# A compressed-interaction network on one core: the prologue in another order, and one product on GpSimd

## The chip, the cores and the metric

One NeuronCore of a Trainium2 chip runs the whole program. The metric is the device time of one execution in microseconds. All arithmetic is in float32.

## What is computed

The reference takes 512 samples of 39 fields with 64 features. Each of three layers makes H, the fields times a 64x64 matrix, and contracts it with the fields and the previous layer's result. Only sums over the features of each layer reach the output.

```
X0 = feature_emb                      # (512, 39, 64)
X = X0
for gw, gb, cw, cb in layers:         # three layers, 64 units each
    H = einsum('bhd,de->bhe', X0, gw) + gb
    Xn = einsum('bhd,bmd,ohm->bod', H, X, cw) + cb[None, :, None]
    pools.append(Xn.sum(axis=-1))
    X = Xn
y = concatenate(pools, axis=-1) @ fcW.T + fcb
```

## The kernel before, in words

Since the output is linear in the third layer's sum, the kernel folds the third layer's weights with the final ones into a vector per unit (`w3`), and that with the second layer's weights `cw2` into a matrix C'. The result of a sample is then two contractions over pairs of fields: A, with the first layer's weights `c1`, which gives x1, and B, with C' (`c2`), which gives a second 64-unit row that is multiplied with x1 and summed.

The 512 samples are 32 pairs of two sides with 8 samples each, so a side has N = 512 columns. A pair goes through seven **units**: A0, A1 and A2 (layer A, j = 0 to 2), B0, B1 and B2 (layer B), and L, a small tile with the products of fields that do not fit into the other six. The order of the units of every pair is the tuple `UNITS`: A0, A1, L, A2, B0, B1, B2. `u` counts units over all pairs.

What a unit needs, engine by engine:

- TensorE, `make_h(m, r)` (L282): H of pair m in two rounds r, from `x0t_sb` and `gw_sb` into two PSUM banks, `hbanks` (banks 4 and 5). VectorE takes them off with `take_h` (L445, L448) into `h_sb`, and ScalarE stores H to DRAM with `store_h` (L386).
- TensorE, `spread_h(u)` (L304): a matmul with a selection matrix `sel` spreads rows of `h_sb` over 128 partitions, into the banks of unit u. Two units are spread ahead of their contraction (`AHEAD`).
- ScalarE, `copy_h(u)` (L404), copies one side for GpSimd. VectorE, `multiply(u)` (L476), multiplies the spread H with tiles of fields for side 0 and a part of side 1, and GpSimd (L551) does the rest of side 1. The products lie in one of three buffers `prod`.
- TensorE, `contract(u)` (L336; L324 for L): the products times the weights, accumulated in bank 6 (A) or 7 (B).

The tiles of fields are 128 partitions of 16 KB: `x0rep` from the input for A (`load_a`, a(m) below), `h3rep` from the stored H for B (`load_b`, b(m)). Both are double buffered by the parity of the pair. L has small tiles of its own, `left_h` and `left_x` (`load_left`, left(m)). `x0t_sb` has batches of two pairs, q = m // 2 (`load_x0t`, x0t(q)): x0t(0) serves pairs 0 and 1, x0t(1) serves pairs 2 and 3.

SyncE issues every load and the two stores that are not H, in an order written out by hand at L212 to L247, and then one round of the loop at L249 for each pair. All go through one DMA queue (q1). ScalarE's stores of H have another (q10).

The prologue makes the weights of B. VectorE multiplies `cw3` by the final weights (L502), sums (L504) and copies into `w3` (L505, L507). TensorE's `make_weights` (L347) makes C' in five chunks of up to 512 columns into banks 0 to 3 and 7, and a column v (L348) into bank 7. ScalarE copies the chunks out (L420) and counts them in `cp_copied`; SyncE stores them to DRAM (`cp_scratch`, L235) and loads them back in another layout as `c2` (L242 to L246, the semaphore `c2_loaded`). `cw3`, `cw2` and a row of ones that is stored beside H (L225) lie in the buffers `prod` before the products do; the copied chunks lie in the second buffer of `h3rep`, where b(1) goes later.

TensorE's program in the prologue is written out at L360 to L367: H of pair 0, the weights, H of pair 1, the spreads of units 0 and 1. In the loop over the units H of pair n+2 is made at the pair's first and third unit (`ROUND_AT`). So H of pair 2 stands ahead of the first contraction, and it is the first that reads x0t(1).

Of the kernel before, what the change touches and what calls it, by code (L numbers as in the profile page):

```python
# [44 lines left out]
ROUND_AT = (0, 2)  # L45
# [7 lines left out]
def kind(u):  # L53
    return UNITS[u % NU]


def counts(per_unit):

    total, out = 0, []
    for u in range(TOTAL):  # L60
        total += per_unit[u % NU]
        out.append(total)
    return out


SIDE1_COUNT = counts([int(own > 0) for own in OWN1])
MAIN_COUNT = counts([int(layer != "L") for layer, _ in UNITS])
LEFT_COUNT = counts([int(layer == "L") for layer, _ in UNITS])


def cin_kernel(nc, x0t, x0p, gw, c1_in, cw2, cw3, fc3_row, cols, rows, sel_in, h_dram, cp_dram, out):
    with ExitStack() as ctx:
# [101 lines left out]
        def first_use(u):  # L174
            return u % NU in (0, AT_L, FIRST_B)
# [4 lines left out]
        def _(sp):  # L180
# [35 lines left out]
            sp.dma_start(fc3_sb[:, :], fc3_row[0:1, :].to_broadcast([O, O])).then_inc(small_in, 16)  # L216
# [3 lines left out]
            sp.dma_start(sel.rearrange("p j c -> p (j c)"), sel_in[:, :]).then_inc(sel_loaded, 16)  # L220
            load_a(0)
# [15 lines left out]
            sp.wait_ge(h_stored[1], 32)  # L237
            load_left(1)
# [13 lines left out]
            for n in range(PAIRS - 2):  # L252
# [9 lines left out]
                load_left(m)  # L262
                after_unit(n * NU + NU - 1)
                load_b(m)
# [7 lines left out]
        def _(pe):  # L272
            def make_h(m, r):
# [33 lines left out]
            def contract(u):  # L307
# [5 lines left out]
                if layer == "A" and j == 0 and n:  # L313
                    pe.wait_ge(x1_taken, n)
                pe.wait_ge(side0_done, u + 1)
                if layer == "L":
                    if n == 0:
                        pe.wait_ge(c2_loaded, 96)
                    else:
                        pe.wait_ge(z_taken, n)  # L320
                    for which, to in enumerate("AB"):
                        here = slice(LEFT_AT[which], LEFT_AT[which] + LEFT_H * LEFT_K[which])
                        for side in range(2):
                            last = nc.tensor.matmul(acc[to][side * O:(side + 1) * O, :], c_left[here, :], buf[here, side, 0, :],  # L324
                                                    start=(to == "B"), stop=False)
                    last.then_inc(contracted, 1)
                    return
                own = OWN1[k]
# [286 lines left out]
```

## Time and profile before

| what | value |
|---|---|
| three runs, median (lowest to highest) | 1047.84 us (1045.71 to 1049.37) |
| the profiled execution's own time | 1047.56 us |
| its span, first to last instruction | 1045.6 us |
| busy: TensorE, VectorE, GpSimd, ScalarE | 94%, 66%, 67%, 16% of the span |
| DMA | 171 MB, 164 GB/s on the mean |

An engine's share of busy time is a mean over the whole span. The page's forty slices of 26 us each show how it is spread, and the chain of waits shows which work ended last. Matmuls of float32 appear twice for each one of the program, so eight matmuls of a unit are x16. The time of a matmul group in the chain is its step in the sequence; a mean in the list of groups is longer, since matmuls overlap.

### The profile page before, as it was taken

How to read it: one execution, taken by the hardware profiler on the slowest of the kernel's cores; microseconds unless marked ns; L12 is line 12 of the kernel's file. 1: busy time of each engine (PE TensorE's matmuls, PEld its weight loads, DVE VectorE, ACT ScalarE, POOL GpSimd, SP SyncE). 2: the span in 40 equal slices, each digit the busy share in tenths (PEclk: the TensorE clock that was granted, in tenths of full speed). 3: DMA queues.
4: the chain of work that ended last, by engine and by line, in shares of the span. 5: the costliest groups of instructions: out<-in, count | busy, mean ns of one | idle time of the engine just before them, and what ended most of it. 6: DMA issues, size and time to landing. Idle time of an engine off the chain costs nothing.

```text
span 1045.6 us, 12245 instructions
## 1 busy us (share of the span) xinstructions
PE 987.4 (94%) x4624; PEld 312.5 (30%) x4624; DVE 691.2 (66%) x719; ACT 167.7 (16%) x262; POOL 699.0 (67%) x198
## 2 busy tenths in 40 slices
PE   3329999999999999999999999999999999999998
PEld 1103333333333333333333333333333333333222
DVE  3306777676677766767776676777667677776664
ACT  1101111111111111111111111111111111111110
POOL 1207766677876667786766768776667877666775
PEclk9999999999999999999999999999999999999999
DMA  7644554455556555555555455455546545544500
GB/s 194 207 142 136 173 189 153 171 176 178 179 161 192 161 159 177 173 188 156 193 171 166 159 186 189 145 190 168 182 147 202 184 132 190 178 165 144 185 1 0
DMA packets 25570, 171.03 MB, mean 164 GB/s; under 512 B 3925, under 2 KB 4799, under 8 KB 17153
## 3 DMA queue, kind: packets, MB, share of 16 engines
q1 hardware_dynamic: 17193, 154.92, 46.2%
q10 hardware_dynamic: 8320, 15.34, 4.9%
q8 instruction: 37, 0.61, 0.2%
q14 instruction: 20, 0.16, 0.1%
HBM read 154.50 MB, written 15.75 MB: 163 GB/s over the span
## 4 chain that ended last, share of the span: by engine, by line
PE 94%; DMA 3%; DVE 1%; SPq 1%; issue 0%; ACTq 0%; DVEq 0%
PE ps L336 66%; PE ps L304 19%; PE ps L282 6%; PE ps L324 3%; DMA h_scratch<-h_sb 2%; DMA x0t_sb<-x0t_dram 1%; PE ps L347 1%; DMA gb_sb<-gw_dram 0%; DVE h_sb L445 0%; SPq L242 0%; DVE w L504 0%; DVE prod L502 0%; SPq L204 0%; SPq L203 0%; SPq L212 0%
## 5 line engine op out<-in xcount | busy, mean ns | idle before, releaser
L336 PE MATMUL ps<-prod,c 128*64 128x512 f32 x3072 | 701.9, 599 | 0.0
L551 POOL TENSOR_TENSOR prod<-hpool,x0rep 128x1536 f32<-128x1536 f32 x96 | 331.7, 3455 | 277.9 <-ACT hpool L404 277.9
L551 POOL TENSOR_TENSOR prod<-hpool,h3rep 128x1536 f32<-128x1536 f32 (+1 forms) x96 | 364.0, 3820 | 58.1 <-ACT hpool L404 58.1
L476 DVE TENSOR_TENSOR prod<-ps,x0rep 128x2048 f32<-128x2048 f32 x192 | 277.2, 1486 | 165.5 <-PE ps L304 165.5
L336 PEld LDWEIGHTS ps<-prod,c 128*64 128x64 f32 x3072 | 203.8, 137 | 460.0 <-issue 460.0
L476 DVE TENSOR_TENSOR prod<-ps,h3rep 128x2048 f32<-128x2048 f32 (+1 forms) x160 | 255.0, 1643 | 32.2 <-PE ps L304 32.2
L404 ACT COPY hpool<-ps 128x512 f32<-128x512 f32 x192 | 112.5, 586 | 742.1 <-PE ps L304 742.1
L304 PE MATMUL ps<-h_sb,sel 39*128 39x512 f32 x768 | 215.1, 637 | 0.0
L445 DVE TENSOR_TENSOR h_sb<-ps,gb_sb 104x256 f32<-104x256 f32 x192 | 69.6, 418 | 127.4 <-PE ps L282 127.4
L282 PE MATMUL ps<-gw_sb,x0t_sb 64*104 64x194 f32 x512 | 62.0, 362 | 47.1 <-DMA x0t_sb<-x0t_dram 36.6
L304 PEld LDWEIGHTS ps<-h_sb,sel 39*128 39x128 f32 x768 | 60.3, 186 | 130.9 <-issue 104.9
L282 PEld LDWEIGHTS ps<-gw_sb,x0t_sb 64*104 64x104 f32 x512 | 40.2, 175 | 97.9 <-issue 47.9
L466 DVE TENSOR_TENSOR prod<-ps,left_x 56x1024 f32<-56x1024 f32 x32 | 38.6, 1207 | 1.4 <-issue 1.4
L410 ACT ACTIVATE x_sb<-ps,cols_sb 128x512 f32<-128x512 f32 x32 | 22.0, 687 | 95.1 <-PE ps L336 95.1
L324 PE MATMUL ps<-prod,c_left 18*64 18x512 f32 (+1 forms) x256 | 34.8, 613 | 0.0
L398 ACT COPY ps<-left_h 56x1024 f32<-56x1024 f32 x32 | 32.4, 1011 | 0.8 <-DVE prod L476 0.8
L484 DVE SCALAR_TENSOR_TENSOR z<-ps,cols_sb,x_sb 128x512 f32<-128x512 f32 x32 | 23.5, 734 | 8.1 <-PE ps L336 8.1
L486 DVE TENSOR_REDUCE ysum<-z 128x8 f32<-128x512 f32 x32 | 22.0, 686 | 1.1
L347 PE MATMUL ps<-prod,w 64*40 64x512 f32 (+1 forms) x10 | 8.5, 1037 | 7.0 <-DVE w L507 7.0
L324 PEld LDWEIGHTS ps<-prod,c_left 18*64 18x64 f32 (+1 forms) x256 | 6.6, 129 | 24.3 <-issue 24.3
L448 DVE TENSOR_TENSOR hsum<-ps,gb_sb 104x4 f32<-104x4 f32 x64 | 9.7, 152 | 0.0
L517 DVE TENSOR_TENSOR vcols<-ps,cols_sb 104x2 f32<-104x2 f32 x1 | 0.2, 160 | 9.0 <-ACT h3rep L420 9.0
(29 smaller groups left out, 20.7 us busy)
## 6 DMA issues: line engine op xcount, KB each, us to landing
x0rep<-x0p_dram SPq DMA_DIRECT2D x32, 1872.0 KB
h3rep<-h_scratch SPq DMA_DIRECT2D x32, 1872.0 KB
h_scratch<-h_sb ACTq DMA_DIRECT2D x64, 234.0 KB
x0t_sb<-x0t_dram SPq DMA_DIRECT2D x16, 416.0 KB, 3.4
x0rep<-x0p_dram SPq DMA_DIRECT2D x32, 176.0 KB
h3rep<-h_scratch SPq DMA_DIRECT2D x32, 176.0 KB
left_h<-h_scratch SPq DMA_DIRECT2D x32, 96.0 KB
left_x<-h_scratch SPq DMA_DIRECT2D x32, 96.0 KB
```

Source lines behind the costliest of these rows:

```text
L282: last = nc.tensor.matmul(hbanks[0:ROWS, par, b * COLS_PAD:(b + 1) * COLS_PAD], x0t_sb[half, m // BATCH % 2, m % BATCH, 2 * r + b, :], gw_ ...
L304: nc.tensor.matmul(bank(u, side), sel[rows_, j, :], h_sb[rows_, n % HBUFS, int(layer == "B")].rearrange("p b e -> p (b e)"), start=True, s ...
L324: last = nc.tensor.matmul(acc[to][side * O:(side + 1) * O, :], c_left[here, :], buf[here, side, 0, :], start=(to == "B"), stop=False)
L336: last = nc.tensor.matmul(acc[layer][side * O:(side + 1) * O, :], weights, buf[:, side, i, :], start=(k == 0 and i == 0), stop=(j == J - 1 ...
L398: nc.scalar.copy(banks, left_h[:, u // NU % 2, :]).then_inc(left_copied, 1)
L404: nc.scalar.copy(hpool[:, (done - 1) % HPOOLS, :], bank(u, 1)).then_inc(hpool_copied, 1)
L410: nc.scalar.activation(x1_sb[:, :], acc["A"], ACT.Identity, bias=cb1).then_inc(x1_taken, 1)
L445: nc.vector.tensor_tensor(out=dst[:, layer], in0=src[:, :, :, cut], in1=bias, op=ALU.add)
L466: nc.vector.tensor_tensor(out=prod[0:LEFT_ROWS, u % PRODS, :, 0, :], in0=banks, in1=left_x[:, u // NU % 2, :].rearrange("p (s n) -> p s n" ...
L476: nc.vector.tensor_tensor(out=prod[:, u % PRODS, side, 0:own, :], in0=h, in1=x_tiles(u)[:, 0:own, side * N:(side + 1) * N], op=ALU.mult).t ...
L484: nc.vector.scalar_tensor_tensor(out=z[:, :], in0=acc["B"], scalar=fc1, in1=x1_sb[:, :], op0=ALU.add, op1=ALU.mult).then_inc(z_taken, 1)
L551: nc.gpsimd.tensor_tensor(out=prod[:, u % PRODS, 1, own:I, :], in0=h, in1=x_tiles(u)[:, own:I, N:2 * N], op=ALU.mult).then_inc(pool_done, 1)
```

## The change

- SyncE: x0t(1) is issued right after the first loads, ahead of the wait for the stored H of pair 0; before it stood behind b(1). `sel` and a(0) come before the small constants and `cw2`. left(0) moves behind a(1), and left(1) behind the loads of `c2`.
- TensorE: the spreads of units 0 and 1 stand ahead of the weights; H of pair 1 is made at units 0 and 1, H of pair 2 at units 3 and 5. The chunks of C' go through banks 4, 5 and 7 in turn (`cp_bank`), so chunks 3 and 4 wait for a copy of an earlier one.
- The product `cw3` times final weights is GpSimd's. VectorE sums it. Its three small operations on constants (`const_row`, `const_y`) move to the start of pair 1.
- Pair 0 alone has the order A0, A1, A2, B0, B1, B2, L. Its x1 is taken after L, and the wait for `c2` stands at B0.
- `OWN1`, the part of side 1 that VectorE does, has the same values by unit as before.

The diff, cut to its core:

```diff
+FIRST_UNITS = (("A", 0), ("A", 1), ("A", 2), ("B", 0), ("B", 1), ("B", 2), ("L", None))
...
 def kind(u):
-    return UNITS[u % NU]
+    return (UNITS if u >= NU else FIRST_UNITS)[u % NU]
+
+
+def rounds_before(u):
+
+    n, k = divmod(u, NU)
+    if n == 0:
+        return {0: [(1, 0)], 1: [(1, 1)], 3: [(2, 0)], 5: [(2, 1)]}.get(k, [])
+    return {0: [(n + 2, 0)], 2: [(n + 2, 1)]}.get(k, []) if n + 2 < PAIRS else []
...
+        def cp_bank(c):
+            return (ps[:, 4, :], ps[:, 5, :], acc["B"])[c % 3]
...
             sp.dma_start(cw3_sb, cw3[:, :]).then_inc(cw3_loaded, 16)
-            sp.dma_start(fc3_sb[:, :], fc3_row[0:1, :].to_broadcast([O, O])).then_inc(small_in, 16)
+            sp.dma_start(fc3_sb[:, :], fc3_row[0:1, :].to_broadcast([O, O])).then_inc(cw3_loaded, 16)
+            sp.dma_start(sel.rearrange("p j c -> p (j c)"), sel_in[:, :]).then_inc(sel_loaded, 16)
+            load_a(0)
             sp.dma_start(cols_sb[:, :], cols[:, :]).then_inc(small_in, 16)
             sp.dma_start(rows_sb[:, :], rows[:, :]).then_inc(small_in, 16)
             sp.dma_start(cw2_sb, cw2[:, :]).then_inc(cw2_loaded, 16)
-            sp.dma_start(sel.rearrange("p j c -> p (j c)"), sel_in[:, :]).then_inc(sel_loaded, 16)
-            load_a(0)
...
+            load_x0t(1)
             sp.wait_ge(h_stored[0], 32)
             sp.wait_ge(ones_stored, 32)
-            sp.wait_ge(left_set, 1)
-            load_left(0)
             load_b(0)
             sp.wait_ge(cp_copied, 5)
             sp.dma_start(cp_dram[:, :], cp_sb).then_inc(cp_stored, 16)
             load_a(1)
-            sp.wait_ge(h_stored[1], 32)
-            load_left(1)
+            sp.wait_ge(left_set, 1)
+            load_left(0)
             sp.wait_ge(cp_stored, 16)
...
+            sp.wait_ge(h_stored[1], 32)
+            load_left(1)
             load_b(1)
-            load_x0t(1)
             sp.wait_ge(h_made, 4)
             load_x0t(2)
...
                 if 2 * m + r:
                     pe.wait_ge(h_taken, 2 * m + r)
+                if 2 * m + r == 2:
+
+                    pe.wait_ge(cp_copied, 5)
...
+                if layer == "B" and n == 0 and j == 0:
+                    pe.wait_ge(c2_loaded, 96)
+
+                    pe.wait_ge(cp_copied, 5)
+                    pe.wait_ge(w3_steps, 6)
...
             pe.wait_ge(gw_done, 3)
-            for m in range(2):
-                for r in range(2):
-                    make_h(m, r)
-                if m == 0:
-                    make_weights()
-
-            pe.wait_ge(cp_copied, 5)
-            pe.wait_ge(w3_steps, 6)
+            for r in range(2):
+                make_h(0, r)
             pe.wait_ge(sel_loaded, 16)
             for u in range(AHEAD):
                 spread_h(u)
+            make_weights()
             for u in range(TOTAL):
-                n, k = divmod(u, NU)
-                if k in ROUND_AT and n + 2 < PAIRS:
-                    make_h(n + 2, ROUND_AT.index(k))
+                for m, r in rounds_before(u):
+                    make_h(m, r)
                 if u + AHEAD < TOTAL:
                     spread_h(u + AHEAD)
                 contract(u)
...
             def take_x1(n):
-                act.wait_ge(contracted, n * NU + END_A + 1)
+                act.wait_ge(contracted, n * NU + END_A + 1 if n else NU)
...
+            pool.wait_ge(cw3_loaded, 32)
+            by_q = cw3_sb.rearrange("o (h q) -> o h q", q=O)
+            nc.gpsimd.tensor_tensor(out=by_q, in0=by_q, in1=fc3_sb[:, :].unsqueeze(1).to_broadcast([O, F, O]), op=ALU.mult).then_inc(w3_steps, 1)
             for u in range(TOTAL):
```

The places below are written as each engine's instructions in program order; a name in brackets is a semaphore that the instruction waits for.

**TensorE, from the weights to the first contraction.** L347 (L373 in the change) makes the chunks of C', L348 (L375) the column v, L282 (L299) is H, L304 (L321) a spread, L359 a contraction in the change. Before:

```order
L347 MATMUL ps<-prod,w 40x512 [waits cw2_loaded,w3_made]
L347 MATMUL ps<-prod,w 40x512 x3
L347 MATMUL ps<-prod,w 40x448
L348 MATMUL ps<-cols_sb,w 104x1
L282 MATMUL ps<-gw_sb,x0t_sb 104x194 [waits h_taken,x0t_in0]
L282 MATMUL ps<-gw_sb,x0t_sb 104x194 x3
L282 MATMUL ps<-gw_sb,x0t_sb 104x194 [waits h_taken]
L282 MATMUL ps<-gw_sb,x0t_sb 104x194 x3
L304 MATMUL ps<-h_sb,sel 128x512 [waits sel_loaded,h_taken,w3_steps,cp_copied]
L304 MATMUL ps<-h_sb,sel 128x512 x3
L282 MATMUL ps<-gw_sb,x0t_sb 104x194 [waits h_taken,x0t_in1]
L282 MATMUL ps<-gw_sb,x0t_sb 104x194 x3
```

In the change, from the spreads on:

```order
L321 MATMUL ps<-h_sb,sel 128x512 [waits h_taken,sel_loaded]
L321 MATMUL ps<-h_sb,sel 128x512 x3
L373 MATMUL ps<-prod,w 40x512 [waits h_taken,cw2_loaded,w3_made]
L373 MATMUL ps<-prod,w 40x512 x2
L373 MATMUL ps<-prod,w 40x512 [waits cp_copied]
L373 MATMUL ps<-prod,w 40x448 [waits cp_copied]
L375 MATMUL ps<-cols_sb,w 104x1 [waits cp_copied]
L299 MATMUL ps<-gw_sb,x0t_sb 104x194 [waits cp_copied,h_taken,x0t_in0]
L299 MATMUL ps<-gw_sb,x0t_sb 104x194 x3
L321 MATMUL ps<-h_sb,sel 128x512 [waits side0_done]
L321 MATMUL ps<-h_sb,sel 128x512 [waits side1_done,hpool_copied]
L359 MATMUL ps<-prod,c 64x512 [waits side1_done,side0_done,c1_loaded]
```

The spreads of units 0 and 1 have moved ahead of the weights, one half of pair 1's H follows them, and the contraction of unit 0 comes where H of pair 2 (`x0t_in1`) stood.

**TensorE, the first use of `c2`.** Before, it is at the small tile of pair 0:

```order
L282 MATMUL ps<-gw_sb,x0t_sb 104x194 [waits h_taken]
L282 MATMUL ps<-gw_sb,x0t_sb 104x194 x3
L304 MATMUL ps<-h_sb,sel 128x512 [waits side0_done] x2
L324 MATMUL ps<-prod,c_left 64x512 [waits c2_loaded,side0_done]
L324 MATMUL ps<-prod,c_left 64x512 x3
L304 MATMUL ps<-h_sb,sel 128x512 [waits side0_done]
L304 MATMUL ps<-h_sb,sel 128x512 [waits side1_done,hpool_copied]
L336 MATMUL ps<-prod,c 64x512 [waits side1_done,side0_done]
```

In the change it is at B0, the fourth unit:

```order
L299 MATMUL ps<-gw_sb,x0t_sb 104x194 [waits h_taken,x0t_in1]
L299 MATMUL ps<-gw_sb,x0t_sb 104x194 x3
L321 MATMUL ps<-h_sb,sel 128x512 [waits side0_done]
L321 MATMUL ps<-h_sb,sel 128x512 [waits side1_done,hpool_copied]
L359 MATMUL ps<-prod,c 64x512 [waits side0_done,w3_steps,side1_done,cp_copied,c2_loaded]
L359 MATMUL ps<-prod,c 64x512
L359 MATMUL ps<-prod,c 64x512 [waits pool_done]
```

The wait for `c2_loaded` stands three contractions into the program, and behind H of pair 2 and the spread of B2.

**SyncE, from the end of the first loads.** `x0rep` is a tile a(m), `h3rep` a tile b(m). Before:

```order
L228 DMA c_left<-c_dram 18x64
L203 DMA left_h<-h_scratch 18x1x1024 [waits left_set,ones_stored,h_stored0]
L204 DMA left_x<-x0p_dram 18x1x1024
L203 DMA left_h<-h_scratch 24x1x1024
L204 DMA left_x<-h_scratch 24x1x1024
L189 DMA h3rep<-h_scratch 117x1x4096
L190 DMA h3rep<-h_scratch 11x4096
L235 DMA cp_scratch<-h3rep 40x2496 [waits cp_copied]
L189 DMA x0rep<-x0p_dram 117x1x4096
```

In the change:

```order
L239 DMA c_left<-c_dram 18x64
L193 DMA x0t_sb<-x0t_dram 128x832
L200 DMA h3rep<-h_scratch 117x1x4096 [waits ones_stored,h_stored0]
L201 DMA h3rep<-h_scratch 11x4096
L245 DMA cp_scratch<-h3rep 40x2496 [waits cp_copied]
L200 DMA x0rep<-x0p_dram 117x1x4096
L201 DMA x0rep<-x0p_dram 11x4096
L214 DMA left_h<-h_scratch 18x1x1024 [waits left_set]
L215 DMA left_x<-x0p_dram 18x1x1024
L214 DMA left_h<-h_scratch 24x1x1024
L215 DMA left_x<-h_scratch 24x1x1024
L252 DMA c<-cp_scratch 117x1x192 [waits cp_stored]
```

x0t(1) stands first; b(0), the store of C', a(1) and left(0) follow, and then the loads of `c2` without left(1) between.

## Rows read from the trace of the kernel before

**Rows 1.** The page: busy time of TensorE, and its and the DMA's forty slices.
```profile
PE 987.4 (94%) x4624; PEld 312.5 (30%) x4624; DVE 691.2 (66%) x719; ACT 167.7 (16%) x262; POOL 699.0 (67%) x198
...
PE   3329999999999999999999999999999999999998
...
DMA  7644554455556555555555455455546545544500
```

**Rows 2.** Chain that ended last, in order of time: start us, us, what.
```profile
19.49 8.54 PE ps L347 x10
28.03 0.26 PE ps L348
...
34.38 17.10 DMA h_scratch<-h_sb
...
60.67 12.11 DMA x0t_sb<-x0t_dram
...
72.82 1.62 PE ps L282 x8
74.45 4.87 PE ps L336 x16
79.31 1.06 PE ps L304 x4
80.37 3.58 PE ps L336 x16
83.95 0.84 PE ps L282 x8
84.79 0.86 PE ps L304 x4
```

**Rows 3.** SyncE's own waits until 60 us: who for whom, us, times, longest us.
```profile
SPq L203 <- DMA h_scratch<-h_sb: 23.0, 2, 20.0
SPq L231 <- DMA h_scratch<-prod: 12.9, 1, 12.9
```

**Rows 4.** Timeline: start us, us, engine, line, operation, count [idle before <-releaser].
```profile
3.13 0.47 SPq L215 DMA_DIRECT2D prod<-cw_dram  x1
...
8.94 0.35 SPq L228 DMA_DIRECT2D c_left<-c_dram  x1
...
13.70 2.69 DVE L502 TENSOR_TENSOR prod<-prod,fc_sb 64x2496 f32<-64x2496 f32 x1
16.42 2.75 DVE L504 TENSOR_REDUCE w<-prod 64x39 f32<-64x2496 f32 x1
...
19.26 0.18 DVE L507 COPY w<-w 64x39 f32<-64x39 f32 x1
...
28.55 0.53 ACT L420 COPY h3rep<-ps 40x448 f32<-40x448 f32 x1 [1.40 <-PE ps L348]
...
31.18 1.63 PE L282 MATMUL ps<-gw_sb,x0t_sb 64*104 64x194 f32 x8 [1.26 <-DVE hsum L448]
...
32.60 3.62 PE L304 MATMUL ps<-h_sb,sel 39*128 39x512 f32 x8
...
34.64 5.68 DVE L476 TENSOR_TENSOR prod<-ps,x0rep 128x2048 f32<-128x2048 f32 x4 [0.63 <-PE ps L304]
...
35.79 6.81 POOL L551 TENSOR_TENSOR prod<-hpool,x0rep 128x1536 f32<-128x1536 f32 x2 [31.51 <-ACT hpool L404]
```

**Rows 5.** Two stretches: us, busy time of each engine (count), PEclk, DMA share, GB/s.
```profile
28.30:49.00 20.70, 6.66 (x25) 3.39 (x24) 8.16 (x13) 2.71 (x4) 6.81 (x2) 1.00 0.77 249
51.50:60.70 9.20, 0.00 (x0) 0.00 (x0) 0.00 (x0) 0.00 (x0) 0.00 (x0) 1.00 0.28 81
```

**Rows 6.** DMA issues in the first 12 us: KB each, median us to landing.
```profile
prod<-cw_dram SPq DMA_DIRECT2D x2, 624.0 KB, 8.0
x0t_sb<-x0t_dram SPq DMA_DIRECT2D x1, 416.0 KB, 3.6
```

**Rows 7.** Timeline: ScalarE takes a pair's first layer.
```profile
91.36 0.69 ACT L410 ACTIVATE x_sb<-ps,cols_sb 128x512 f32<-128x512 f32 x1 [2.97 <-PE ps L336]
```

More of the change, by code:

```diff
@@ L60, in counts @@
     for u in range(TOTAL):
-        total += per_unit[u % NU]
+        total += per_unit(u)
         out.append(total)
     return out
-SIDE1_COUNT = counts([int(own > 0) for own in OWN1])
-MAIN_COUNT = counts([int(layer != "L") for layer, _ in UNITS])
-LEFT_COUNT = counts([int(layer == "L") for layer, _ in UNITS])
+SIDE1_COUNT = counts(lambda u: int(OWN1[kind(u)] > 0))
+MAIN_COUNT = counts(lambda u: int(kind(u)[0] != "L"))
+LEFT_COUNT = counts(lambda u: int(kind(u)[0] == "L"))
 def cin_kernel(nc, x0t, x0p, gw, c1_in, cw2, cw3, fc3_row, cols, rows, sel_in, h_dram, cp_dram, out):
@@ L261, in _ @@
                 sp.wait_ge(h_stored[m % 2], (m // 2 + 1) * 32)
-                load_left(m)
+                if n:
+                    load_left(m)
                 after_unit(n * NU + NU - 1)
+                if n == 0:
+                    load_left(m)
                 load_b(m)
@@ L324, in contract @@
                             last = nc.tensor.matmul(acc[to][side * O:(side + 1) * O, :], c_left[here, :], buf[here, side, 0, :],
-                                                    start=(to == "B"), stop=False)
+                                                    start=(n > 0 and to == "B"), stop=(n == 0))
                     last.then_inc(contracted, 1)
                     return
-                own = OWN1[k]
+                own = OWN1[kind(u)]
+                begins = j == 0 and (layer == "A" or n == 0)
+                ends = j == J - 1 and n > 0
                 for i in range(I):
@@ L336, in contract @@
                         last = nc.tensor.matmul(acc[layer][side * O:(side + 1) * O, :], weights, buf[:, side, i, :],
-                                                start=(k == 0 and i == 0), stop=(j == J - 1 and i == I - 1))
+                                                start=(begins and i == 0), stop=(ends and i == I - 1))
                 last.then_inc(contracted, 1)
@@ L412, in _ @@
             store_h(0)
-            act.wait_ge(small_in, 48)
+            for u in range(AHEAD):
+                copy_h(u)
             for c in range(5):
@@ L416, in _ @@
                 act.wait_ge(cp_made, c + 1)
-                if c == 4:
-                    act.wait_ge(v_made, 1)
-                src = (ps[:, c, :] if c < 4 else acc["B"])[0:F + 1, 0:cut.stop - cut.start]
-                nc.scalar.copy(cp_sb[:, cut], src).then_inc(cp_copied, 1)
-            store_h(1)
-            for u in range(AHEAD):
-                copy_h(u)
+                nc.scalar.copy(cp_sb[:, cut], cp_bank(c)[0:F + 1, 0:cut.stop - cut.start]).then_inc(cp_copied, 1)
+            act.wait_ge(small_in, 32)
             for u in range(TOTAL):
@@ L427, in _ @@
                     copy_h(u + AHEAD)
-                if k == ROUND_AT[-1] + 1 and n + 2 < PAIRS:
-                    store_h(n + 2)
-                if k == END_A:
+                for m, r in rounds_before(u - 1) if u else ():
+                    if r == 1:
+                        store_h(m)
+                if k == (END_A if n else NU - 1):
                     take_x1(n)
@@ L468, in multiply @@
                     return
-                for side in range(2 if OWN1[k] else 1):
-                    own = OWN1[k] if side else I
+                for side in range(2 if OWN1[kind(u)] else 1):
+                    own = OWN1[kind(u)] if side else I
                     dve.wait_ge(spread, 2 * MAIN_COUNT[u] - 1 + side)
@@ L540, in _ @@
                     continue
[L541 removed]
+                if first_use(u):
                     wait_loaded(pool, u)
+                if u == 2:
+                    pool.wait_ge(cp_made, 5)
                 if u == 1:
@@ L547, in _ @@
                     pool.wait_ge(contracted, u - PRODS + 1)
-                own = OWN1[u % NU]
+                own = OWN1[kind(u)]
                 pool.wait_ge(hpool_copied, MAIN_COUNT[u])
```

51 lines of the change are left out of this document (24 added, 27 removed).

## The prediction

> **What bounds the kernel now.** First the page: TensorE is busy 94% of the span, and its slices of 26 us read 3, 3, 2 and then 9 to the end [rows 1]. So the kernel is TensorE's work with some 73 us of prologue before it, and only the prologue has time to give. Next the chain in order of time, to see what TensorE waits for there: the weights (8.54 and 0.26 us), the 17.10 us in which H of pair 1 is stored, then a load of x0t that lands 12.11 us after its issue at 60.67, and at 72.82 H of pair 2 [rows 2]. From there the chain is TensorE alone. What it waited for at 72.8 is x0t(1), issued behind b(1), while the products of units 0 and 1 had been ready since about 42.6 (GpSimd: 35.79 + 6.81) [rows 4]. An x0t load at the start landed 3.6 us after issue [rows 6]; this one, behind a 2 MB tile in the same queue, took 12.1. I read from this that one queue serves its transfers about in the order of issue. Third SyncE's waits: it stood 12.9 us for the row of ones, after its issue at 8.94 + 0.35, so until 22.2; and 20.0 us, to 51.5, for the store of pair 1's H, 23.0 us in two waits, so the first was 3.0 us and ended at 25.2 [rows 3, 4].
>
> **How the sum is made.** The work of TensorE after the first contraction of B (B0 of pair 0) is the same in both orders. Before, from 72.82 to the end is 972.8 us without a gap. Ahead of B0's contraction the new order has done H's first round for pair 2 (1.62), the contractions of A0, A1, A2 (4.87, 3.58, 3.58), and the spreads of A2, B0, B1, B2 (three of 1.06, one of 0.86) [rows 2], together 17.7. What remains after B0 begins is 955.1 us. The question is only when B0 begins: when TensorE arrives, and when `c2` lands.
>
> **TensorE's arrival, step by step.**
>
> 1. The product moves to GpSimd. VectorE took 2.69 us for 2496 elements of a partition; GpSimd took 6.81 us for twice 1536, which is 5.5 us for 2496 [rows 4]. `cw3` is issued at 3.13 and lands by 11.1 (8.0) [rows 4, 6]; the product ends by 16.7, and the sum of 2.75 [rows 4] by 19.4, 0.2 later than before. This alone costs nothing, since step 2 is later. If that cover were gone, it would cost the 0.2.
> 2. `cw2` and the constants now come behind a(0). Before, `cw3`, `cw2`, `sel` and a(0) all stood ahead of the ones, and these had landed at 22.2. The same bytes stand ahead now in another order, so `cw2` lands by 22.2; the constants shortly before it, and the two copies behind them take 0.3. The weights begin at about 22.4 instead of 19.49. Ends: 21.0, if `cw2` lands well ahead of the ones, and 24.4, if the constants come last.
> 3. Weights: 8.54 us [rows 2] to 30.9, and the copy of the last chunk (it ended at 29.08, 1.05 after the last chunk's matmul) [rows 4], which need not wait for v now: 31.8. The waits of chunks 3 and 4 for copies 1 and 2 cost nothing: a copy (0.53) is shorter than a chunk (1.71). v lies beside it.
> 4. Half of pair 1's H, 1.63, and the spread of A2, half of 3.62 [rows 4]: 35.3. The products of units 0 and 1 are hidden: the tile a(0) is there by 22.2, GpSimd's take 3.4 each, VectorE's 2.8 [rows 4], and VectorE's second comes right after the weights' copies at 32.
> 5. Contraction of A0, 4.87: 40.2. Then H (0.84), spread (1.06), A1 (3.58), spread (1.06), A2 (3.58), H (0.84), spread (1.06) [rows 2], 12.0 us: **52.2**. VectorE and GpSimd, at 2.8 and 3.4 us a unit under TensorE's 4.6, are ahead of each of these.
>
> TensorE's clock is in these numbers. The column of the granted clock reads 1.00 in every window [rows 5], but H takes 1.63 at 31.18 and 1.62 at 72.82, and 0.84 at 83.95 [rows 2, 4], as at 1.2 and at 2.4 GHz. The weights, ten matmuls in 8.54 us with H directly behind them, did not raise it: that H still took 1.6. So I keep the slow durations until the contraction of A0. The Trainium skill (TensorE: Matmul & The Clock Gate, part 1) says that the clock is low by default and that activity releases it. Read so that the weights would be such activity, that rule would make steps 4 and 5 shorter by 0.79, 0.95 and 1.29, or 3.0 us; the bound would then be `c2` (below) and the forecast 0.5 us lower. The trace speaks against that reading.
>
> **When c2 lands.** SyncE goes on at 25.2 with b(0). Ahead of `c2` in the queue then stand b(0), the store of C', a(1) and left(0). The store of C' is issued at 31.8, which is before b(0) is through. In the trace b(0), this store and a(1) were issued from 28.30 on and were through by about 49.0, 20.7 us, at 249 GB/s with a store of H (0.48 MB, 1.9 us at that rate) beside them [rows 5]. In the change that store of H comes only behind the spread of B1, at about 47. So 25.2 + 20.7 - 1.9 = 44.0. Then left(0) and `c2`: left(1) and `c2` had 9.2 us, at only 81 GB/s [rows 5], with SyncE still issuing. Upper end 9.2, lower end 3.1 (0.77 MB at 249 GB/s). Both are issued long before the queue reaches them, so I take 7.7, nearer to the row of the same transfers: **51.7**, ends 47.1 and 55.1 (with the store of H beside it).
>
> B0 begins at the later of 52.2 and 51.7, so at 52.2. 52.2 + 955.1 is 1007.3. One new wait stays: x1 of pair 0 is taken after L, and pair 1's first contraction waits for it. ScalarE takes 0.69 [rows 7], behind two DMA issues of a store of H; H of pair 3 (0.84) covers it in part. I put 0.5 (0 to 1). VectorE's three constants at pair 1 take under 1 us where it has slack. Span 1007.8; the profiled execution's 1047.56 is 1.96 more than its span, so 1009.8; it stood 0.28 under the median of the runs, so **1010.1 us**, 3.6% faster.
>
> Pairs 1 to 31 keep their order. What they need first: left(1) and b(1) come behind `c2` and the store of pair 1's H. That store is issued at about 47.5 and takes 11.5 (the first one, 13.7 to 25.2) to 17.1 [rows 2]; b(1), with 3 us of issues ahead and 12.1 to land, is there at 74 to 80. B0 of pair 1 is contracted at about 86 and multiplied from 80. That fits, by little at the far end.
>
> **Rivals.**
>
> - *c2 stays late* (0.11). Left and `c2` might be slow in themselves: by row 5 they were through only at 60.7. If `c2` lands at 60.4 as before, B0 is 8.2 later: 1018.3. For it: the low 81 GB/s. Against: no wait for H of pair 1 stands before it now.
> - *The product on GpSimd is late* (0.08). It must end by 19.3 to be hidden. In the trace GpSimd's first product began 0.14 after its copy; but it had 30 us before that. Should the first product need time of its own once its data are there, say the 5.5 us of another product, w3 comes at 25.3, B0 at 55.1: 1013. The Trainium skill (GPSIMD Engine Reference, section 2.1) states that the first call to a freshly loaded kernel pays some 6 us for loading code. No row here shows it; by that figure and a wait until the data are there, an estimate is 1013.5.
> - *A second stall at pair 1* (0.06). If the store of H and b(1) take 17.1 and more, b(1) lands past 83 and each us beyond is lost, up to about 5: 1015.
> - *Nothing gained* (0.02). Removing one wait may show another that ends as late. It would have to be `c2` at 89 or b(1) near 120; row 5 has the bytes through by 60.7.
> - *Slower* (0.02). The tiles of later pairs: b(m) is issued after the last product of pair m-2, so it has more than the time of a pair, (1045.6 - 74.45) / 32 = 30.3 us. If the reordered prologue put SyncE so far behind that each b(m) came after its pair's B0, every pair would wait; over 30 pairs 1.4 us each give back 37, so the tile must take over 31 us instead of 12. With 1.5 us a pair, 45 us in all, the time is 1055. Against it: the slices of the DMA read 4 to 5 tenths there [rows 1].
>
> **Chances and range.** Forecast, 1006.5 to 1013: 0.71. The other cases above: 0.11, 0.08, 0.06, 0.02, 0.02. The low end is `cw2` at 21.0 (-1.4), a quick clock in A0 (-1.3) and no wait for x1 (-0.5), 1006.9, less some tenths. The high end takes in the late `c2`: 1018.5. 0.3% (3 us) is about what the runs can tell from no change. Faster 0.96, same 0.02, slower 0.02.
>
> **What the new profile would show.** The weights begin at 22 to 23; the first contraction at 35; x0t's load lands in the twenties and ends no wait; B0 of pair 0 begins at 52 to 53 with under 1 us of waiting for `c2`; SyncE waits for the store of pair 1's H until about 60; from B0 on TensorE has no gap over 1 us; the slices of TensorE read 9 from the third. The forecast is wrong if `c2` lands after 56, if TensorE idles over 2 us at B0 of pair 1, or if the distance of pairs from the second on is not what it was.

## The result, and the profile after

The changed kernel takes 1015.91 us (median; 1015.0 to 1017.47), before 1048.09 in the runs beside it. The ratio is 0.9697, 95% interval 0.9676 to 0.9718: 3% faster. The profiled execution took 1015.9 us with a span of 1014.0.

The page of the new kernel, the same lines as of before [rows 1]:

```profile
PE 987.4 (97%) x4624; PEld 312.8 (31%) x4624; DVE 691.4 (68%) x718; ACT 167.5 (17%) x262; POOL 704.5 (69%) x199
...
PE   2999999999999999999999999999999999999998
...
DMA  8666856655654554655554654554655555554500
```

TensorE's busy time is the same 987.4 us. The stretch of 3, 3, 2 has shrunk to a single slice, and DMA stands at 6 and more where it read 4. So nothing was saved in work; it begins earlier. The chain in order of time shows what stands ahead of it:

```profile
6.94 16.87 DMA rows_sb<-rows_dram
...
24.02 2.58 DVE w L523
26.60 0.70 issue
27.30 8.52 PE ps L373 x10
...
36.40 0.28 SPq L245
...
39.53 1.47 SPq L214
...
43.31 0.82 SPq L252
...
47.25 11.80 DMA c_left<-cp_scratch
...
59.10 7.09 PE ps L359 x32
66.18 0.84 PE ps L299 x8
...
73.54 0.84 PE ps L299 x8
74.38 3.62 PE ps L359 x16
```

The reader is to see three things. The wait for x0t, 12.11 us in [rows 2], is gone. The weights begin at 27.30, not at 19.49. And from 59.10, where B0 of pair 0 is contracted, TensorE works to the end: 1014.0 - 59.1 = 954.9 us, with H (0.84) ahead of the 3.62 at 74.38 covering the wait for x1 wholly. The long wait for the load of the constants, 16.87 us, leads to a copy on VectorE. The timeline of VectorE and GpSimd around it:

```profile
12.29 5.45 POOL L556 TENSOR_TENSOR prod<-prod,fc_sb 64x2496 f32<-64x2496 f32 x1 [8.01 <-DMA fc_sb<-fc_dram]
...
17.77 2.75 DVE L519 TENSOR_REDUCE w<-prod 64x39 f32<-64x2496 f32 x1 [3.76 <-POOL prod L556]
...
23.13 6.96 POOL L573 TENSOR_TENSOR prod<-hpool,x0rep 128x1536 f32<-128x1536 f32 x2 [5.39 <-DMA x0rep<-x0p_dram]
23.84 0.15 DVE L521 COPY w<-cols_sb 64x1 f32<-64x1 f32 x1 [3.32 <-DMA rows_sb<-rows_dram]
24.02 2.58 DVE L523 COPY w<-w 64x39 f32<-64x39 f32 x1
```

GpSimd's product takes 5.45 us for the 2.69 of [rows 4], and starts when its last operand lands at 12.3. The copy of 39 columns, 0.18 us in [rows 4], takes 2.58 here and ends with GpSimd's first product of unit 0. But what starts the weights is neither: `cw2` lands last. The view of the tile `prod` gives the time from issue to landing of its two loads, `cw3` and `cw2`:

```profile
DMA to landing us min/median/max: 7.5/13.6/19.6
```

The longer is that of `cw2`, issued at 7.59, so it landed at 27.2, and L373 began at 27.30. TensorE then worked without a pause from 36.5, reached B0 at 57.2 and waited 1.9 us for the last part of `c2`. The page's group of contractions ends with its idle time and who ended it:

```profile
L359 PE MATMUL ps<-prod,c 128*64 128x512 f32 x3072 | 702.5, 600 | 1.9 <-DMA c_left<-cp_scratch 1.9
```

Between the store of C' (36.40) and the last load of `c2` (47.25) SyncE issues without a pause; left(0) takes it from 39.53 to 43.31, where the first load of `c2` goes out. Queue traffic in the stretch in which `c2` came, as windows (columns as in rows 5):

```profile
39.00:43.00 4.00, 4.00 (x10) 1.00 (x10) 4.00 (x7) 0.58 (x1) 2.32 (x1) 1.00 0.70 248
43.00:47.00 4.00, 4.00 (x22) 1.46 (x18) 0.83 (x3) 0.00 (x0) 1.11 (x1) 1.00 0.81 184
47.00:51.00 4.00, 4.00 (x20) 1.29 (x20) 3.40 (x5) 0.58 (x1) 2.92 (x1) 1.00 0.71 129
51.00:55.00 4.00, 4.00 (x20) 1.13 (x18) 2.89 (x2) 0.59 (x1) 2.84 (x2) 1.00 0.65 177
```

With a(1), left(0) and `c2` queued together the rate is 248, 184, 129 and 177 GB/s.

### The profile page after: what moved, and what is told of

Same layout as the page of the kernel before. It is cut to its first block, busy times and chain, and to the rows that moved or that the text cites. A ratio compares the mean times of both kernels' runs of the same rounds, so it can differ in the third digit from the quotient of the medians.

```text
span 1014.0 us, 12243 instructions
## 1 busy us (share of the span) xinstructions
PE 987.4 (97%) x4624; PEld 312.8 (31%) x4624; DVE 691.4 (68%) x718; ACT 167.5 (17%) x262; POOL 704.5 (69%) x199
## 4 chain that ended last, share of the span: by engine, by line
PE 95%; DMA 3%; SPq 2%; DVE 0%; issue 0%; ACT 0%; DVEq 0%
PE ps L359 67%; PE ps L321 19%; PE ps L299 5%; PE ps L344 3%; DMA rows_sb<-rows_dram 2%; DMA c_left<-cp_scratch 1%; PE ps L373 1%; SPq L252 0%; DVE w L523 0%; SPq L201 0%; SPq L214 0%; SPq L200 0%; SPq L215 0%; SPq L223 0%; DVE z L502 0%
## 5 line engine op out<-in xcount | busy, mean ns | idle before, releaser
L359 PE MATMUL ps<-prod,c 128*64 128x512 f32 x3072 | 702.5, 600 | 1.9 <-DMA c_left<-cp_scratch 1.9
L359 PEld LDWEIGHTS ps<-prod,c 128*64 128x64 f32 x3072 | 204.4, 137 | 463.2 <-issue 459.9
L321 PE MATMUL ps<-h_sb,sel 39*128 39x512 f32 x768 | 215.8, 639 | 1.4 <-DVE hsum L466 1.4
L321 PEld LDWEIGHTS ps<-h_sb,sel 39*128 39x128 f32 x768 | 60.7, 187 | 130.2 <-issue 103.5
L299 PE MATMUL ps<-gw_sb,x0t_sb 64*104 64x194 f32 x512 | 60.2, 355 | 9.7 <-DVE gb_sb L512 8.1
L299 PEld LDWEIGHTS ps<-gw_sb,x0t_sb 64*104 64x104 f32 x512 | 39.1, 171 | 59.9 <-issue 49.8
L373 PE MATMUL ps<-prod,w 64*40 64x512 f32 (+1 forms) x10 | 8.5, 1034 | 9.5 <-DVE w L523 9.5
L556 POOL TENSOR_TENSOR prod<-prod,fc_sb 64x2496 f32<-64x2496 f32 x1 | 5.4, 5445 | 8.0 <-DMA fc_sb<-fc_dram 8.0
```

The source lines that it names most:

```text
L299: last = nc.tensor.matmul(hbanks[0:ROWS, par, b * COLS_PAD:(b + 1) * COLS_PAD], x0t_sb[half, m // BATCH % 2, m % BATCH, 2 * r + b, :], gw_ ...
L321: nc.tensor.matmul(bank(u, side), sel[rows_, j, :], h_sb[rows_, n % HBUFS, int(layer == "B")].rearrange("p b e -> p (b e)"), start=True, s ...
L359: last = nc.tensor.matmul(acc[layer][side * O:(side + 1) * O, :], weights, buf[:, side, i, :], start=(begins and i == 0), stop=(ends and i ...
```

## The experiments

Each ran beside the kernel before, on the same chip as it; three chips in all, on which the kernel before took 1048.0, 1048.8 and 1048.1 us. Medians are given, and the ratio to before with its interval where it decides. "B0" is the start of its contraction in pair 0.

**x0t alone.** The kernel before with one line moved.

```diff
             sp.dma_start(c_left[here, :], c1_in[128:128 + LEFT_H * LEFT_K[0], 0:O]).then_inc(c1_loaded, 16)
+            load_x0t(1)
...
             load_b(1)
-            load_x0t(1)
```

> The kernel before, with the load of x0t(1) moved ahead and nothing else. Theory 1 (the wait for x0t was the only wait of TensorE that ended last; the next one is c2, at the small tile of pair 0): the contractions of A0 and A1 run from about 43 on, then TensorE waits until c2 lands, at 59 to 60; from L on 960 us of TensorE remain, so the span is 1019 to 1021, 25 us under before. Rival (the rest of the change made the gain, x0t's load is hidden anyway by b(1) and c2, which land at nearly the same time): span above 1035.

1028.16 us, ratio 0.9804 (0.9788 to 0.9821): 20 us faster. The chain around TensorE's wait:

```profile
59.89 2.12 DMA c_left<-cp_scratch
...
62.14 1.98 PE ps L324 x8
64.12 2.01 PE ps L304 x4
66.13 5.60 PE ps L336 x16
```

And windows of it, where the column after the five engines' busy times is the granted clock:

```profile
46.00:62.00 16.00, 2.50 (x16) 0.94 (x12) 4.16 (x7) 0.58 (x1) 4.89 (x2) 0.72 0.35 114
62.00:70.00 8.00, 7.86 (x22) 2.08 (x24) 2.89 (x2) 0.59 (x1) 3.07 (x1) 0.50 0.86 278
70.00:80.00 10.00, 10.00 (x46) 2.87 (x44) 4.73 (x3) 1.86 (x3) 6.65 (x3) 0.99 0.79 281
```

TensorE waited 13.6 us for `c2`, as theory 1 has it, and the rival is out. But the span is 1026.0, not 1019 to 1021. `c2` landed 2 us later than supposed, and L took 1.98 us for the 1.02 it takes at full clock, the spread 2.01 for 1.06, A2 5.60 for 3.58. The granted clock is 0.50 there, the lower level of 1.2 GHz, after those 13.6 us of nothing. That is 4 us that no wait shows.

**x0t back.** The changed kernel with the load behind b(1) again (the two lines of above, the other way).

> The changed kernel, with the load of x0t(1) back behind b(1). Theory 1: TensorE does A0, A1 and A2 as in the change, then waits at H of pair 2 until x0t lands, at 73 to 76; B0 begins at 75 to 78, and with 955 us after it the span is 1030 to 1033, 17 us over the change and 13 under before (the three units done ahead of the wait). Rival (early x0t is the whole gain): the span is that of before, 1045.

1035.77 us, ratio 0.989 (0.9863 to 0.9917). TensorE waited 18.5 us for x0t, B0 began at 75.8, and the span is 1032.4, inside theory 1's 1030 to 1033. The rival is out: with the load late, the units done ahead of the wait are still worth 13 us. Here too the clock was low afterwards: H, the spread and B0 with B1 took 1.62, 1.71 and 8.86 us.

**L third.** Pair 0 in the old order; the flags of the accumulation, the taking of x1 and the place of left(2) follow it back.

```diff
-FIRST_UNITS = (("A", 0), ("A", 1), ("A", 2), ("B", 0), ("B", 1), ("B", 2), ("L", None))
+FIRST_UNITS = UNITS
...
-                if layer == "B" and n == 0 and j == 0:
+                if layer == "L" and n == 0:
                     pe.wait_ge(c2_loaded, 96)
```

> The changed kernel with pair 0 in the old order (the small tile L third, its x1 taken after A2). Theory 1: TensorE has only A0 and A1 to do ahead of c2, so A2's contraction (3.58) and a spread (1.06) come after its landing at 59: 4 to 6 us longer than the change; left(0), which lands at 55.4, lies just ahead of c2 and may add 1 to 2. Rival (the order of units does not matter, since c2 is what ends last in both): within 1 us of the change.

1026.54 us, ratio 0.9791 (0.9776 to 0.9806): 10.6 longer than the change, more than the 4 to 6 expected, with 1 to 2 more for left(0). The longest wait of TensorE (us in total, times, longest):

```profile
PE ps L318 <- DVE prod L481: 9.5, 1, 9.5
```

And the chain that led to it:

```profile
41.85 12.89 DMA left_x<-h_scratch
...
54.81 1.02 ACT ps L416
...
55.95 1.23 DVE prod L481
...
57.23 2.08 PE ps L318 x4
59.30 1.91 PE ps L341 x8
```

The small tile needs left(0) as well, which lands at 54.7, and ScalarE and VectorE must handle it before a spread may have its banks. So TensorE stands idle 9.5 us and comes back at half clock. Theory 1 had left(0) in it, but at 1 to 2 us; neither theory had the two engines' work behind it or the slow clock. The order matters because L stands behind two late loads, not one.

**Product on VectorE.** In the changed kernel.

```diff
             nc.vector.memset(w3[:, :], 0.0).then_inc(w3_steps, 1)
+            dve.wait_ge(cw3_loaded, 32)
+            nc.vector.tensor_tensor(out=by_q, in0=by_q, in1=fc3_sb[:, :].unsqueeze(1).to_broadcast([O, F, O]), op=ALU.mult).then_inc(w3_steps, 1)
...
-            pool.wait_ge(cw3_loaded, 32)
-            by_q = cw3_sb.rearrange("o (h q) -> o h q", q=O)
-            nc.gpsimd.tensor_tensor(out=by_q, in0=by_q, in1=fc3_sb[:, :].unsqueeze(1).to_broadcast([O, F, O]), op=ALU.mult).then_inc(w3_steps, 1)
```

> The changed kernel with the product of cw3 back on VectorE. Theory 1: the sum ends 1.2 us earlier (product from 13.9, sum until 19.3), but the copies wait for the constants at 23.8, so nothing changes: within 0.5 us of the change. Rival (GpSimd's slower product is what made the weights late, 27.3 instead of 22.4): 2 us or more shorter.

1015.76 us against 1015.91, the intervals of the ratio on top of each other (0.9674 to 0.9703): no difference. GpSimd's slower product is hidden. (The weights began at 26.56, and TensorE waited 3.0 us for `c2`.)

**Copy early.** In the changed kernel, the copy of the columns ahead of the wait for the constants.

```diff
-            dve.wait_ge(small_in, 32)
-            nc.vector.tensor_copy(w3[:, F:F + 1], fc2).then_inc(w3_steps, 1)
-            dve.wait_ge(w3_steps, 4)
-            nc.vector.tensor_copy(w3[:, SIDE1:SIDE1 + F], w3[:, 0:F]).then_inc(w3_made, 1)
+            dve.wait_ge(w3_steps, 3)
+            nc.vector.tensor_copy(w3[:, SIDE1:SIDE1 + F], w3[:, 0:F]).then_inc(w3_steps, 1)
+            dve.wait_ge(small_in, 32)
+            dve.wait_ge(w3_steps, 4)
+            nc.vector.tensor_copy(w3[:, F:F + 1], fc2).then_inc(w3_made, 1)
```

> The changed kernel; the copy of w3's 39 columns stands ahead of the wait for the constants, so it runs at 20.5, when GpSimd does nothing. Theory 2 (the copy took 2.58 us instead of 0.18 since GpSimd's first product, 23.13 to 26.6, kept VectorE from the memory it shares with it): the copy takes 0.18 again, and the weights begin when cw2 is there, at about 26, 1.0 to 1.5 us earlier; the span is 1 to 1.5 us shorter. Rival (the copy is slow for another reason, such as the DMA traffic at that time): it is as slow or the weights do not begin earlier; no change.

1014.66 us, ratio 0.9679 (0.9662 to 0.9696), which overlaps the change's. The copy took 0.18 us at 20.46, as theory 2 has it, but the weights began at 28.38, not at 26, since `cw2` landed at 28.3 (20.7 us after its issue) in this run. So the start of the weights is not the copy's doing. What held the copy is not settled by this run, as it moved the copy away from the DMA traffic too; the next one does that. B0 began at 58.38 without a wait for `c2`, 20.9 us after the store of C' (issued at 37.47).

**GpSimd later.** In the changed kernel GpSimd's first product waits for w3.

```diff
                 pool.wait_ge(hpool_copied, MAIN_COUNT[u])
+                if u == 0:
+                    pool.wait_ge(w3_made, 1)
```

> The changed kernel; GpSimd's first product waits until w3 is there. Theory 2, mended (the copy of 2.58 us was kept waiting by GpSimd's product beside it, but cw2 lands at 27.2 and sets the start of the weights anyway): the copy, still at 24 and among the same DMA traffic, takes 0.2 us, and the weights begin at 26.5 to 28 as before; span within 0.7 us of the change. Rival a (DMA traffic slows the copy): it still takes 2 us or more. Rival b (the copy did set the start): the weights begin at 24.4 and 2 us or more are gained.

1014.68 us, ratio 0.9686 (0.9671 to 0.97): no difference that can be told. Its timeline:

```profile
24.30 0.15 DVE L521 COPY w<-cols_sb 64x1 f32<-64x1 f32 x1 [4.38 <-DMA rows_sb<-rows_dram]
24.48 0.17 DVE L523 COPY w<-w 64x39 f32<-64x39 f32 x1
24.83 6.81 POOL L575 TENSOR_TENSOR prod<-hpool,x0rep 128x1536 f32<-128x1536 f32 x2 [7.69 <-DVE w L523]
...
26.93 3.60 PE L373 MATMUL ps<-prod,w 64*40 64x512 f32 x4 [9.37 <-issue]
```

At the same time, among the same transfers, and with the only change that GpSimd does nothing, the copy takes 0.17 us. Rival a is out. The weights begin at 26.93, 2.3 us after w3, on `cw2`: rival b is out too. The span, 1015.1, is 1.1 above the change and not within the 0.7 expected: TensorE waited 2.4 us for `c2`, and B0 and B1 took 8.78 us instead of 7.09.

**Constants and cw2 first.** In the changed kernel.

```diff
-            sp.dma_start(sel.rearrange("p j c -> p (j c)"), sel_in[:, :]).then_inc(sel_loaded, 16)
-            load_a(0)
             sp.dma_start(cols_sb[:, :], cols[:, :]).then_inc(small_in, 16)
             sp.dma_start(rows_sb[:, :], rows[:, :]).then_inc(small_in, 16)
             sp.dma_start(cw2_sb, cw2[:, :]).then_inc(cw2_loaded, 16)
+            sp.dma_start(sel.rearrange("p j c -> p (j c)"), sel_in[:, :]).then_inc(sel_loaded, 16)
+            load_a(0)
```

> The changed kernel with the constants and cw2 again ahead of sel and a(0). Theory 2: the constants land by 11, the copies follow the sum at 20.5 at 0.2 us each, the weights begin at 20.9 instead of 27.3, TensorE is at B0 at 50.8 and c2 lands 6.4 us earlier too, at 52.7: the span is 5.5 to 6.5 us shorter. Rival (a(0) comes later, so GpSimd's first products and with them the first contraction wait, and the gain is given back): under 2 us shorter, with TensorE waiting for products of A0 or A1.

1011.82 us, ratio 0.9654 (0.9638 to 0.967), 4 us under the change by the medians, 2.5 by the spans (1011.5), less than the 5.5 to 6.5 expected. The chain:

```profile
19.30 0.19 DVE w L523
...
19.53 8.55 PE ps L373 x10
...
28.66 10.36 DMA cp_scratch<-h3rep
...
42.96 10.74 DMA c_left<-cp_scratch
...
53.75 9.93 PE ps L359 x32
```

And the window behind the wait, granted clock after the busy times:

```profile
53.70:58.00 4.30, 4.25 (x10) 1.24 (x12) 0.00 (x0) 0.00 (x0) 0.67 (x1) 0.50 0.45 130
```

The weights begin at 19.53, and B0 5.35 us earlier than in the change. But TensorE arrived at 49.0 and waited 4.7 us for `c2`, and then B0 and B1 took 9.93 us instead of 7.09, at a granted clock of 0.50. Half the gain went into the clock. `c2` landed at 53.70, only 5.35 us earlier than in the change, though the weights began 7.8 earlier: its loads wait until the store of C' has landed, which took 10.36 us here, behind b(0). The Trainium skill (TensorE: Matmul & The Clock Gate, part 1) has the clock low by default and released by activity; the trace agrees, with 0.50 behind this wait of 4.7 us and 1.00 behind the 1.9 us of the change. By it a gain at one arrival is whole only where TensorE need not wait for the other, which "both first" below tries.

**c2 first**, and **left later.** In the changed kernel `load_a(1)`, the wait for `left_set` and `load_left(0)` stand behind the six loads of `c2`; in the second, only `load_left(0)` with its wait.

```diff
             sp.dma_start(cp_dram[:, :], cp_sb).then_inc(cp_stored, 16)
-            load_a(1)
-            sp.wait_ge(left_set, 1)
-            load_left(0)
...
             sp.dma_start(c_left[LEFT_AT[1]:LEFT_ROWS, :], by_h).then_inc(c2_loaded, 16)
+            load_a(1)
+            sp.wait_ge(left_set, 1)
+            load_left(0)
```

> The changed kernel with the loads of c2 directly behind the store of C', and a(1) and left(0) behind them. Theory 3 (c2 is late only because 2.4 MB stand ahead of it in its queue): c2 lands at 46 to 48, before TensorE arrives at B0 at 57.2; the wait of 1.9 us goes, and a(1), which lands at 56 to 58, is needed only at 64. Span 1.5 to 2 us shorter. Rival (c2's loads are slow in themselves, 10 us or more from the issue): c2 lands past 55 and less than 1 us is gained; or a(1) comes too late and pair 1 waits.

> The changed kernel with left(0) behind the loads of c2, a(1) still ahead. Theory 3a (the small transfers of left(0), issued just ahead of c2, cost c2 3 to 4 us): c2 lands at 55 to 56, the wait at B0 is gone or under 0.5: 1.5 to 2 us shorter. Rival (a(1) is what holds c2 up; left(0) runs beside it on other DMA engines): under 0.7 us.

1014.05 us (0.9656 to 0.9686) and 1013.64 us (0.965 to 0.9681). Both take 2.5 us off the span (1011.5 and 1011.4), and in both TensorE has no wait at B0, which begins at 56.75 and 56.65. The weights began 0.2 and 0.6 us earlier than in the change, so some 1.9 of the 2.5 is the wait. In left_later `c2` was there at most 20.8 us after the store of C' (35.84 to 56.65), against 22.7 in the change, and its first load was issued at 39.93, right where left(0) had stood (39.53). That fits left(0) as the cause, but does not show it: in "copy early", with left(0) still ahead, it was there within 20.9 us too. So the time from the store differs between profiles with left(0) ahead by about as much as the move takes off it. Against the change's own interval the gain of either is not certain.

**Spreads after the weights.** In the changed kernel.

```diff
-            pe.wait_ge(sel_loaded, 16)
-            for u in range(AHEAD):
-                spread_h(u)
             make_weights()
+            pe.wait_ge(sel_loaded, 16)
+            for u in range(AHEAD):
+                spread_h(u)
```

ScalarE's two copies for GpSimd move behind its copies of the chunks likewise.

> The changed kernel with the spreads of units 0 and 1, and their copies, behind the weights as before the change. Theory: TensorE does the same 3.8 us of work later instead of in the idle time before 27.3, and the first contraction then waits for products that start only behind the spread: GpSimd's first ends at about 42 and its second at 45.5. TensorE arrives at B0 4 to 5 us later, at 61 to 62, c2 at 59 does not matter: 2 to 4 us longer than the change. Rival (TensorE had 1.9 us of waiting at B0 and the rest is hidden too): within 1 us.

1016.87 us, ratio 0.9698 (0.9683 to 0.9713): the same as the change, so the rival holds as measured, and not the theory of 2 to 4 us more. B0 began at 59.48, without a wait for `c2`. TensorE came 2.3 us later than in the change (57.2), of which the wait for `c2` would have taken 1.9 anyway; and `cw2` landed 1.3 us earlier here (weights at 26.03). With the weights at the change's 27.30 the same steps would put B0 at 60.75 (an estimate), 1.65 us later than in the change; so early spreads may be worth that much, which the earlier `cw2` hides. GpSimd's products did not hold it: H and a spread lie between, 3.5 us.

**Both first.** Constants and `cw2` first, and `c2` first, together.

> The changed kernel with both moves: the constants and cw2 ahead of sel and a(0), and the loads of c2 ahead of a(1) and left(0). Theory 4 (the two arrivals at B0 of pair 0, TensorE's and c2's, are all that is left, and each move alone was hidden by the other): TensorE arrives at about 49 as in cw2_first, c2 at about 40 (its store issued at 28.7, the load 8.7 us behind it, as in c2_first); no wait, so no fall of the clock either; B0 begins at 49 to 50, the span is 1004 to 1005, 9 to 10 us under the change, against 2.5 for either alone. Rival (a(1) or left(0), now later, or the store of pair 1's H, take over): a wait of 2 us or more at pair 1 and a span above 1007.

1006.82 us (1006.0 to 1009.14), ratio 0.9616 (0.96 to 0.9631), below the change's interval: 9 us faster than the change, 41 faster than before. The chain:

```profile
19.73 8.55 PE ps L373 x10
...
28.98 1.63 PE ps L299 x8
30.61 1.71 PE ps L321 x4
32.31 5.31 PE ps L359 x16
...
39.32 3.58 PE ps L359 x16
...
49.25 7.02 PE ps L359 x32
```

And windows from the weights to B0 and behind it:

```profile
19.70:49.20 29.50, 29.19 (x102) 9.69 (x102) 17.30 (x22) 4.60 (x8) 17.17 (x5) 1.00 0.58 192
49.20:62.00 12.80, 12.80 (x64) 4.48 (x64) 6.18 (x9) 2.11 (x3) 7.61 (x2) 1.00 0.52 160
```

TensorE is busy 29.19 of the 29.5 us from the weights to B0, B0 begins at 49.25, and the clock is at 1.00 in the window. 49.25 + 954.9 is 1004.1; the span is 1004.0. The rival is out: TensorE had no wait at pair 1. The timeline of the same run shows when the tile a(0) was there:

```profile
22.69 2.89 DVE L494 TENSOR_TENSOR prod<-ps,x0rep 128x2048 f32<-128x2048 f32 x2 [3.01 <-DMA x0rep<-x0p_dram]
```

and SyncE's waits when the ones behind it in the queue were, 12.4 us after its last issue, at 9.48 + 0.37, so at 22.3:

```profile
SPq L242 <- DMA h_scratch<-prod: 12.4, 1, 12.4
```

The ones landed ahead of the tile that was issued before them.

**Both first, product on VectorE.** Both first, with the edit of the product.

> The same with the product of cw3 on VectorE too. Theory: in both_first the weights begin right behind w3 (19.5), and GpSimd's product ends at 16.4 where VectorE's would end at 16.5, since GpSimd starts as soon as the data are there, at 11, and VectorE is busy until 13.8. So within 0.5 us of both_first. Rival (VectorE is twice as fast at it, so w3 comes 2 to 3 us earlier): 2 us shorter.

1010.08 us, ratio 0.963 (0.9611 to 0.9648), with a span of 1004.1 in the profiled execution against 1004.0. Its weights began at 19.14 instead of 19.73, A0's contraction took 5.95 us instead of 5.31, and B0 began at 49.29 instead of 49.25. Its other three runs lie between 1009.7 and 1010.5, those of both first between 1006.1 and 1009.1; the profile shows no cause for that, and it stays open; the intervals overlap. VectorE's product is not faster here.

## Why the prediction was right, and where a step was off

The forecast was 1010.1 us, the result 1015.91, in the range of 1006.5 to 1018.5. It lies beyond 1013, where the forecast's own case with its chance of 0.71 ended; only the room left for a late `c2` takes it in. The frame is the one that was named: one wait for x0t, B0 of pair 0 as the point from which everything is fixed, and two arrivals there. Both arrivals were put too early, and each by a step whose reasoning did not hold.

- *What remains after B0*: forecast 955.1, measured 954.9. Pairs 1 to 31 kept their course; b(1) was issued at 61.6 and no wait of TensorE followed.
- *Step 1, the product on GpSimd*: forecast 5.5 us and hidden, measured 5.45; w3_vector shows it hidden. The operand `fc3` came at 12.3, not 11.1, which cost nothing.
- *Step 2 missed.* The weights were put at 22.4, with 24.4 as the upper end; they began at 27.30. The step took `cw2` to land by 22.2, because the same bytes had stood ahead of the ones before, and these had landed at 22.2. It landed at 27.2. SyncE's wait for the ones in the change, from 10.05:

```profile
SPq L242 <- DMA h_scratch<-prod: 15.3, 1, 15.3
```

So the ones (the two small stores of the row of ones) were there at 25.3, 1.9 us before `cw2`, which stands ahead of them in the queue, and in "both first" they were there before a(0). A small transfer's landing does not show that the large ones ahead of it have landed: that is 1.9 of the 5.0 us. The other 3.1 are that the ones too came later than before, with the same bytes ahead of them. The DMA moved 247 GB/s from 13.7 to 20 us, and 295 before. The store of H is beside it in both (issued at 13.93 and 13.70), and with x0t(1) back behind b(1) the ones came at 25.1 all the same, so neither explains it; the cause stays open. cw2_first shows the size: 27.30 becomes 19.53 with `cw2` and the constants back in their place.
- *Steps 3 to 5*, from the weights to B0: forecast 29.8 us, measured 29.9 (27.30 to 57.2). A0's contraction was 5.66 instead of 4.87, the rest together 0.7 shorter than in the sum. The weights' matmuls at the slow duration (8.52) bear out the choice of the row over the reading that they would raise the clock.
- *c2's landing*: forecast 51.7, measured 59.05, beyond the upper end of 55.1. Counted from the store of C', 4.6 of the 7.4 us are its later issue, at 36.40 instead of 31.8, which is step 2's; 2.8 are the time from there, 22.7 us instead of 19.9. b(0) was issued at 27.43, not 25.2, and was still through before the store of C' went out, behind which a(1) stands: from 36 to 37 us the DMA's share was 0.02. But step 2 is not all of it. In cw2_first the weights began 2.9 us ahead of the forecast's 22.4, and `c2` landed at 53.70, still 2.0 behind the 51.7. The sum took left(0) and `c2` to be issued long before the queue reaches them. They were not: the loads of `c2` wait until the store of C' has landed (cw2_first), and in the change SyncE's issues follow one another until 47.25, while the store and a(1), 2.5 MB at the 249 GB/s of the sum, would be through at 46.4, an estimate. How the 2.8 us divide between the issuing and the slower transfers is not shown.
- *The wait for x1*: forecast 0.5, measured none.

Together: B0 at 59.10 instead of 52.2 is +6.9; -0.2 and -0.5 after it; span 1014.0 against 1007.8, +6.2. Of the 6.9, TensorE's arrival at 57.2 makes 5.0, 4.9 of it the landing of `cw2`, and the wait for `c2` 1.9.

Of its own signs, "the weights begin at 22 to 23" and "B0 begins at 52 to 53" did not come, nor did "the first contraction at 35" (39.8) and "under 1 us of waiting for `c2`" (1.9), and `c2` landed after 56, which it had named as a sign that it would be wrong; the others (no wait for x0t, none over 1 us after B0, the store of pair 1's H awaited until 58.5) came.

Of the rivals, the one of a late `c2` (60.4, 1018.3) comes nearest in time, but not by its mechanism alone: `c2` was late in part because the weights were, and in part in itself, as cw2_first shows. The one of a late product on GpSimd did not come; GpSimd's product began at 12.29, where its last operand landed, and took 5.45 us, so none of the 6 us that the prediction names is seen behind the operand. What GpSimd did hold up is a copy, which no step had: 2.4 us that `cw2` covered.

The gain, taken apart. Before, TensorE resumed at 72.8 with 972.8 us to go; after, at 59.1 with 954.9. So 13.7 us come from waiting less long and 17.9 from work done ahead of the wait. The early x0t alone gives 20 us (x0t_only), and the order of units is worth 10 us in the changed kernel (l_third), since it puts work that needs neither `c2` nor left(0) ahead of the wait for them. Part of these 10 us is made by the change itself, which moved left(0) back: all of the change but the order of units (l_third, 1026.54) is only 1.6 us faster than the early x0t alone (1028.16). What the change gave away is `cw2` and the constants behind a(0), and a(1) and left(0) ahead of `c2`: 9 us (both_first).

## What to carry to other kernels

When a prologue feeds an engine that is then busy to the end, find the point from which the rest is fixed, and list every arrival there; a move that helps one arrival shows its worth only when the others are early too (2.5 and 2.5 us of span alone, 10 together). When a load is moved back in a queue, do not date its landing by a small transfer behind it: here the ones were there at 25.3 and `cw2`, ahead of them, at 27.2. Count also the issues of the engine that starts the transfers, and the landing that they wait for. And a wait may cost more than its length: price the work behind it at the clock that follows.

## What the runs showed that was not expected

**A wait that lowers the clock costs twice.** After TensorE had waited 1.9 us, B0 and B1 took 7.09 us; after 2.4 us (GpSimd later) 8.78, with a mean granted clock of 0.62 from 58.5 to 63; after 3.0 us (product on VectorE) 8.64, with 0.67 from 58 to 63; after 4.7 us, 9.93, with 0.50; after 18.5 us, 8.86, with H and a spread at half clock ahead of them.

**A copy held by GpSimd.** VectorE's copy of 64x39 float32 within SBUF took 2.58 us (2.4 to 2.8 in six of the kernels) while a GpSimd product ran, and 0.17 to 0.19 in those where GpSimd did nothing at that time; the copy of one column, 23.84 in the timeline above, took 0.15 beside the same product, and VectorE's products from PSUM run beside GpSimd's all through. The Trainium skill (SBUF — State Buffer, section "Who interferes with whom") says that the two engines share a pair of ports under an exclusive lock, held for a whole instruction. The trace agrees for the copy: it ended at 26.60, where GpSimd's first of two products (6.96 us from 23.13) ended. On this kernel it cost nothing.
